# ScalarE's order of Gelus and factors in three coupling cycles, and where two small products stand on TensorE

### Which function is being tuned?

```python
def _coupling_net(h, w1, b1, w2, b2, w3, b3, w4, b4):   # 128 -> 128 -> 64 -> 32 -> 1
    h = _gelu(h @ w1 + b1)
    h = _gelu(h @ w2 + b2)
    h = _gelu(h @ w3 + b3)
    return jax.nn.sigmoid(h @ w4 + b4)
...
gf = _global_net(x.mean(axis=1, keepdims=True), ...)
out = x
for _ in range(3):
    tf = _coupling_net(out, ...)
    combined = 0.7 * gf + 0.3 * tf
    coupling = BASE_COUPLING + adaptive_range * (combined - 0.5) * 2.0
    out = out + coupling * _twist(out)      # _twist swaps and negates quarters of the 128 columns
...
x = _layernorm(x + out, axis=-1)
```

### What was edited?

`coupling_order` of the second and third cycle puts the twist of batch 0 right behind its first layer, and the twist of batch 1 behind that of batch 1. ScalarE gets an order of its own: the narrow Gelu of the second pair stands between the factors of batches 0 and 1, and the first Gelu of the next cycle between the factors of batches 2 and 3. No instruction is added or left out, and TensorE's order in the first cycle stays.

```diff
     if c == 0:
         return ["in0", "in1", "in2", "last", "mid0", "in3", "gn0", "low0", "mid1", "gn1", "tw0", "tw1", "gn2", "th0", "low1", "tw2", "tw3", "th1"]
-    return ["in0", "in1", "tw0", "in2", "mid0", "in3", "low0", "mid1", "tw1", "th0", "low1", "tw2", "tw3", "th1"]
+    return ["in0", "tw0", "in1", "tw1", "in2", "mid0", "in3", "low0", "mid1", "th0", "low1", "tw2", "tw3", "th1"]
+
+
+FACTOR_STEPS = {"th0": ["fa0"], "low1": ["low1", "fa1"], "th1": ["fa2", "fa3"]}
+
+
+def scalar_order():
+
+    steps = []
+    for c in range(CYCLES):
+        for step in coupling_order(c):
+            if c and step == "in0":
+                steps.insert(len(steps) - 1, (c, step))
+            else:
+                steps += [(c, part) for part in FACTOR_STEPS.get(step, [step])]
+    return steps
...
-            for c, step in [(c, step) for c in range(CYCLES) for step in coupling_order(c)]:
+            for c, step in scalar_order():
...
-                elif kind == "th":
-                    for b in (2 * int(i), 2 * int(i) + 1):
-                        factors(c, b)
+                elif kind == "fa":
+                    factors(c, int(i))
```

### What did one profiled run look like?

How to read it: one execution, slowest core, us unless ns; L and a number is a source line. 1 busy time by engine, 2 the same in 40 slices (tenths; PEclk the granted TensorE clock), 3 DMA queues, 4 the chain that set the end, 5 groups by cost and what they waited for, 6 DMA issues and landing times.

```text
span 1111.9 us, 18207 instructions
## 1 busy us (share of the span) xinstructions
PE 1032.9 (93%) x6782; PEld 883.1 (79%) x6782; DVE 736.6 (66%) x1726; ACT 511.6 (46%) x939; POOL 228.3 (21%) x307
## 2 busy tenths in 40 slices
PE   6969899998998799999999999999999999999884
PEld 3747788886877488989999999999999999999521
DVE  5877857555676768877767667658576657663236
ACT  4346544335235545444434544434444435443373
POOL 7112300053702221212121111112111112110001
PEclk9989989999999799999999999999999999999997
DMA  7100000000001000000000000000000000000001
GB/s 236 8 1 1 1 1 1 1 1 2 1 1 39 1 1 2 1 2 1 1 2 1 1 1 2 1 2 2 1 2 1 2 1 1 2 1 1 1 0 39
DMA packets 16130, 10.14 MB, mean 9 GB/s; under 512 B 9207, under 2 KB 15275, under 8 KB 15531
## 3 DMA queue, kind: packets, MB, share of 16 engines
q1 hardware_dynamic: 16043, 8.97, 2.8%
HBM read 7.61 MB, written 1.05 MB: 8 GB/s over the span
## 4 chain that ended last, share of the span: by engine, by line
PE 82%; DVE 10%; ACT 5%; issue 2%; POOL 1%; DMA 0%; POOLq 0%; DVEq 0%; ACTq 0%
PE PS L1516 78%; PE PS L1528 2%; PE PS L1894 1%; DVE st L1034 1%; DVE X_ODD L1045 1%; DVE BIG L1125 1%; DVE mx L1122 1%; ACT BIG L772 1%; POOL rs L586 1%; DVE X_EVEN L1045 1%; ACT BIG L742 1%; ACT REG L996 1%; DVE mv L1037 1%; DVE KB L1341 1%; ACT REG L999 0%
## 5 line engine op out<-in xcount | busy, mean ns | idle before, releaser
L1516 PEld LDWEIGHTS PS<-VXA,BIG 128*128 128x128 f32 (+1 forms) x3136 | 401.0, 192 | 26.7
L1516 PE MATMUL PS<-VXA,BIG 128*128 128x65 f32 (+2 forms) x3136 | 396.1, 271 | 0.0
L966 ACT ACTIVATE BIG<-PS 128x512 f32<-128x512 f32 (+1 forms) x320 | 189.9, 594 | 228.8 <-PE PS L1516 228.0
L1400 DVE TENSOR_REDUCE mxm<-PS 128x1 f32<-128x512 f32 x256 | 170.7, 688 | 81.6 <-PE PS L1516 76.8
L1516 PE MATMUL PS<-QA,KA 128*128 128x512 f32 (+1 forms) x320 | 145.1, 453 | 0.1
L1516 PE MATMUL PS<-QB,KB 128*128 128x512 f32 (+1 forms) x320 | 125.9, 393 | 0.0
L1516 PE MATMUL PS<-KA,QA 128*128 128x512 f32 (+1 forms) x512 | 115.6, 330 | 1.3 <-DVE mxm L1400 0.6
L934 ACT ACTIVATE KA<-PS,b1s 64x78 fp32r<-64x78 f32 (+1 forms) x128 | 64.4, 503 | 89.5 <-PE PS L1516 87.8
L1516 PEld LDWEIGHTS PS<-KA,QA 128*128 128x128 f32 x512 | 86.9, 190 | 21.0 <-DVE mxm L1400 1.9
L688 POOL CAST KA<-KA 64x78 fp32r<-64x78 f32 (+1 forms) x128 | 55.2, 431 | 227.7 <-ACT KA L934 224.0
L688 POOL CAST QB<-QA 64x512 fp32r<-64x512 f32 x64 | 39.1, 611 | 257.6 <-ACT QA L934 257.4
(11 more groups left out here) (261 smaller groups left out, 1545.9 us busy)
## 6 DMA issues: line engine op xcount, KB each, us to landing
X_EVEN<-in_x SPq DMA_DIRECT2D x4, 256.0 KB, 4.0
VXA<-in_L_ffn_Wg SPq DMA_DIRECT2D x1, 1024.0 KB, 5.7
VXA<-in_L_ffn_Wu SPq DMA_DIRECT2D x1, 1024.0 KB, 7.7
VXA<-in_L_ffn_Wd SPq DMA_DIRECT2D x1, 1024.0 KB, 9.5
REG<-in_L_xattn_Wkv SPq DMA_DIRECT2D x1, 1024.0 KB, 4.8
QB<-crow SPq DMA_DIRECT2D x64, 2.0 KB
out<-X_EVEN SPq DMA_DIRECT2D x4, 256.0 KB, 2.3
wq1s<-in_L_xattn_Wq SPq DMA_DIRECT2D x1, 512.0 KB, 8.6
```

The costliest lines, as they stand in the source:

```text
L966: act.activation(PX[0:rows, g % 4, :], PS[0:rows, g % 2, :], ACT.Exp, scale=SCALE_W).then_inc(pw_ready, 1)
L1400: dve.tensor_reduce(mxm[:, p % 2, h, m:m + 1], PS[:, 2 + g % 2, :], AX.X, ALU.max).then_inc(mu_free, 1)
L1516: return pe.matmul(dst, lhsT, rhs, start=start, stop=stop, **kw)
```

### How long did it take before?

| what | us |
|---|---|
| median of 3 runs (lowest, highest) | 1113.96 (1112.74, 1114.60) |
| the profiled execution | 1113.69 |
| its span | 1111.9 |
| TensorE busy in the span | 1032.9 (93%) |
| VectorE busy | 736.6 (66%) |
| ScalarE busy | 511.6 (46%) |

### What was expected?

TensorE was taken to bound the three coupling cycles, with 2.00 us of holes each. A period shorter by 1.65 us, twice, gives 3.3, less 0.45 for the later first return: 2.9 off 1113.96, so 1111.1 us, range 1110.0 to 1113.0.

### Faster or slower?

Run time stayed within half a per cent, down by 0.33%.

| | before | after |
|---|---|---|
| median, eight runs each (lowest, highest), us | 1113.25 (1112.55, 1114.60) | 1109.60 (1108.85, 1110.76) |
| span of the profiled execution, us | 1111.9 | 1107.8 |
| first Tanh of the first cycle to the end of the span, us | 55.93 | 52.15 |
| period of the coupling cycles, us | 16.04 | 13.88 and 13.87 |
| last cycle's first Tanh to the first return on VectorE, us | 5.58 | 6.19 |

The ratio is 0.9967, 95% interval [0.9958, 0.9975]: 3.65 us faster, 0.33%.

A forecast was written before the change was run, and what follows sets the result against it.

The forecast's parts named there:

- What bounds the cycles: Coupling cycles: TensorE bounds them, busy 14.04 of 16.04 us; its holes of 0.95 and 1.05 us end on ScalarE.
- The last layer of batches 2 and 3 starts 0.8 us earlier, at 3.07 us after the first Tanh, then waiting for the second Tanh: Coupling cycles: narrow Gelu moved behind one Tanh and Identity pair ends near 2.3, so this layer starts at 3.07, not 3.83.
- The third first layer (that of batch 2) starts near 8.2 us after the Tanh: Coupling cycles: next cycle's first Gelu starts near 5.8, not 8.0, twists fill the wait; layer starts near 8.2, not 8.78.
- One twist fewer before the next Tanh: TensorE, between the third first layer and the next Tanh: one twist fewer stands there, worth 1.0 us.
- A period of 14.4 us, close to the 14.04 of TensorE's work, 3.3 us saved in all: Coupling cycles: period falls from 16.04 to about 14.4 us, saving 1.65 twice, 3.3 in all.
- The first return comes 0.45 later: After the last cycle, VectorE: second state ends at 5.3, not 4.58 us, so the first return starts about 0.45 later, once.
- The way to end not faster: Coupling cycles: delayed second and fourth factors hold up first layers; period falls only 0.4, the later return eats it: 1113.6 us.
- The time: Whole kernel: 1111.1 us, 2.9 below 1113.96, range 1110.0 to 1113.0; chance of faster by over 0.2%: 0.71.

### Why the direction was right and the time outside the range

The main cause of the gain: in the coupling cycles TensorE is the limit, and the change took 1.73 of its 2.00 us of waiting per cycle, and 0.44 us of its busy time, so the period (from the first Tanh of a cycle to that of the next) fell from 16.04 to 13.88 us, twice. Along the path of a cycle, the second layer of batches 0 and 1 starts 8.70 instead of 9.81 us after the first Tanh (1.11 saved), and from there to the next Tanh it takes 5.18 instead of 6.23 us (1.05), as the twist of batch 1 no longer stands there. Once, at the end, 0.61 us was given back: VectorE's first work on the states turned back after the last cycle (the first return) came later. In all that makes 2 x 2.16 - 0.61 = 3.7 us, and 3.65 were measured (1113.25 to 1109.60). Alone, ScalarE's new order saved 1.15 us a cycle (1110.66 us in all, where 19 runs of the kernel before took 1112.97) and the new place of the twists 1.06 (1110.92 us). Neither hid the other: the Gelus end earlier what TensorE waits for, and the twist of batch 1, taken from its old place before the last layer, is hidden in a wait.

Point by point:

- **What bounds the cycles.** The prediction said TensorE, with holes that end on the narrow Gelu (behind the third layer) and on the next cycle's first Gelu. Right: the two holes of 0.95 and 1.05 us shrank to one of 0.27.
- **The last layer of batches 2 and 3 starts 0.8 us earlier, at 3.07 us after the first Tanh, then waiting for the second Tanh.** Right in mechanism; it starts at 3.16, so 0.67 saved. With the narrow Gelu alone put back behind the factors of batches 0 and 1, the period went from 13.88 to 14.55, the same 0.67.
- **The third first layer (that of batch 2) starts near 8.2 us after the Tanh.** This is the step that failed, by the size of one term: it started at 7.75. The prediction charged the four products ahead of it about 1.0 us each, so that 5.13 us lay between the last layer and the third first layer; 4.59 did. Products of one form that stand in TensorE's queue and wait for nothing start 0.86 us after one another; their shown length of 1.02 us covers 0.16 us of the next. The kernel before showed it too: from 1060.86 to 1062.68 it started two first layers in 1.82 us, 0.91 each on average. A kernel with two twists more in that queue had a period longer by 1.72 us, 0.86 each, where the shown length would have made it 2.04. Per cycle this is 0.54 us, in two cycles 1.08; the last layer, 0.09 us later than forecast in each cycle, takes 0.18 of that back.
- **One twist fewer before the next Tanh.** Right: 6.2 us were forecast between the third first layer and the next Tanh, 6.13 measured, against 7.26 before.
- **A period of 14.4 us, close to the 14.04 of TensorE's work, 3.3 us saved in all.** The period went below 14.04. Busy time was read as the work to be done, but it hangs on where the products stand, and it fell to 13.60 with the same products. The twist of batch 1 took 1.06 us from start to start between products of other forms and 0.86 among first layers and twists (0.20 less); the twist of batch 0 stood before a hole, where its full shown length of 1.02 counts, and now 0.86 does (0.16 less); the third first layer took 1.03 behind a wait and 0.95 without it (0.08 less). That is the 0.44. Measured 4.33 saved in two cycles.
- **The first return comes 0.45 later.** Right in kind, 0.61 in size. With ScalarE's order of before in the last cycle alone the return came as early as before (5.58 us after the Tanh instead of 6.19), and the stretch from the first Tanh to the end fell by 0.54 us.
- **The way to end not faster,** that the delayed second and fourth factors hold up first layers: the second state is ready 5.44 us after the Tanh, and the second first layer starts at 6.04, behind the twist of batch 0. With both twists back in their old places and ScalarE's new order kept, TensorE did meet this wait (1.28 us between the starts of the first two first layers), but the second layer's wait for the second Gelu covered it. The fourth state is ready 9.45 us after the Tanh and the fourth first layer starts at 9.71, so it holds nothing up either.
- **The time.** 1111.1 was worked out from 1113.96, the median of three runs; over eight runs the kernel before took 1113.25. So 0.7 us of the miss is the baseline, and 0.75 the mis-sized terms (3.65 against 2.9). Either miss alone would have left the time inside the range; its lower end left no room for both. The half that the baseline made is bad luck and says nothing of the mechanism; the other half is the price of a product.

On the 0.2 us between the two prices of a product: the dear twist did not stand next to a wait. It has no semaphore, and in its old place the Gelu that the product behind it needs had ended 1.22 us before that product started. But it stood between products of other forms, and there the two weight loads of a product began only with the product itself, after 0.76 or 0.81 us in which the loader stood idle, while among products of one form the loads ran ahead of their products, mostly 0.24 us after one another. A product with another form on one side took 0.95 or 0.96 us from start to start, on both sides 1.05 or 1.06. Behind a wait that TensorE really met the loads were late in the same way. The Trainium skill, "TensorE: Matmul & The Clock Gate", section "LDWEIGHTS (loading the stationary operand)", gives the time of a load as its columns over 1.2, 107 ns for 128 columns; an estimate by that page is 0.11 us for each load that is not hidden. The measured prices lie 0.10 apart, which agrees, though the record of a single load is 0.19 us long here. That the exposed loads are the cause, and what in the change of form exposes them, was not tested by itself.

### What carries over to other kernels?

On a saturated TensorE price a product by the distance between starts in the surrounding where it will stand (among products of its own form, or at a change of form), not by its shown length, and don't take busy time as a floor. When an in-order engine sits between two chains, put first what the limiting engine waits for next, even in the middle of a pair of like operations, and fill the wait that is left with products whose inputs are ready; the two kinds of gain can add. Look at where the repetition ends: an order that is right between cycles can hold up what follows the last one.

### What did the runs show of the hardware?

- A 128x512 product in float32 (two matmul records) has shown lengths of 1.02 to 1.13 us and prices that are shorter: 0.86 us from start to start among products of its own form that wait for nothing, 0.96 with a product of another form on one side, 1.06 with one on both, at a granted clock of 1.00 in these cycles. The Trainium skill, "Perfetto Trace Analysis", section "Tensor Engine Instruction (MATMUL, LD_WEIGHTS)", says that the end of a matmul in the trace is an estimate from its size; the rows here agree, with lengths that overlap the next start by 0.16 us.
- In executions whose work ahead of the cycles was the same, the first Tanh of the first cycle started between 1054.46 and 1056.19 us. That drift of 1.7 us is larger than single parts of this change, while the periods repeated to 0.01 us: such parts are read from the periods and not from the time of one run.
- In the kernel after, ScalarE started a Tanh that reads another bank 0.57 us after a Gelu with a shown length of 0.67 us (1061.44 to 1062.01); the Identity that reads what the Tanh wrote started 0.76 to 0.78 us after it.
